# Single f32 gate and up product in every tile, and another order of the stages ahead of the expert tiles

### What is the reference?

```python
x = x + layernorm(attn(layernorm(x)))         # attn: DFT over the sequence, 64 of 512 frequencies kept,
x = x + layernorm(ffn(layernorm(x)))          #   softmax over them of Re(q * conj(k)), times v, back, w_out
# ffn, x: (8 x 512, 128), 8 experts, 2 of them for each token
top_vals, top_idx = top_k(x @ router_w, 2)
importance = softmax(top_vals)
gate = silu(einsum('th,ehf->etf', x, w1))     # h 128, f 256
up = einsum('th,ehf->etf', x, w3)
expert_out = einsum('etf,efh->eth', gate * up, w2)
out = einsum('te,eth->th', combine, expert_out)
```

### What was edited?

Gate and up are one f32 product in all 87 tiles; the tiles w13h, w13l, xh and xl and all operations that write them are gone. The load of w13 is issued later, the first tokens' loads earlier. Moments of the first norm are taken for groups 2 and 3 apart. On TensorE the counts (`sums`) stand between the halves of a transform, scores, logits and fillers have other places, 24 fillers ahead of the first tile are gone and those ahead of the logits are 24 for each of two groups (before 20 for one). ScalarE does rows 0 and 1 of group 1's second norm and VectorE the other six (before four and four); the order on both changes with it.

```diff
-WAIT_START, WAIT_LOGITS, WAIT_SPREAD, WAIT_TURN, WAIT_TILES, WAIT_SUMS, WAIT_LAST = 125, 20, 11, 8, 24, 170, 48
+WAIT_START, WAIT_LOGITS, WAIT_SPREAD, WAIT_TURN, WAIT_SUMS, WAIT_LAST = 125, 24, 11, 8, 170, 48
...
-        BY_ACT = TG + TS
+        BY_ACT = TG + 2
...
             tokens_in(1)
+            tokens_in(2)
             sp.dma_start(back[:], back_in).then_inc(s_back, 16)
-            sp.dma_start(w13[:], w13_in).then_inc(s_w13, 16)
-            tokens_in(2)
+            tokens_in(3)
             sp.dma_start(xt[0][:, 0:TG * P], xt_in[:, 0:TG * P]).then_inc(s_xt0, 16)
-            tokens_in(3)
...
             zeros(1)
+            sp.dma_start(w13[:], w13_in).then_inc(s_w13, 16)
...
-            def high_of_w13(c):
-                part = slice(c * E * 2 * F // SPLITS, (c + 1) * E * 2 * F // SPLITS)
-                pool.wait_ge(s_w13, 16)
-                nc.gpsimd.tensor_copy(w13h[:, part], w13[:, part]).then_inc(s_w13h, 1)
-
-            def low_of_w13(c):
-                part = slice(c * E * 2 * F // SPLITS, (c + 1) * E * 2 * F // SPLITS)
-                pool.wait_ge(s_w13h, c + 1)
-                nc.gpsimd.tensor_tensor(w13l[:, part], w13[:, part], w13h[:, part].bitcast(F32), ALU.subtract).then_inc(s_w13l, 1)
...
-            high_of_w13(0)
-            high_of_w13(1)
-            pool.wait_ge(s_of, 1)
-            low_of_w13(0)
-            low_of_w13(1)
-            high_of_w13(2)
-            low_of_w13(2)
-            for c in range(POOL_LOW, SPLITS):
-                high_of_w13(c)
...
-            def high(j, k):
+            def whole(j, k):
 
                 act.wait_ge(s_xt, j + 1)
-                nc.scalar.activation(xh[:, k % 2, :], pb[k % 2][:, 0:P], ACT.Copy).then_inc(s_xh, 1)
-
-            def whole(j, k):
-
-                act.wait_ge(s_xt, j + 1)
-                nc.scalar.activation(xw[:, k % 2, :], pb[k % 2][:, 0:P], ACT.Copy).then_inc(s_xh, 1)
+                nc.scalar.activation(xw[:, k % 2, :], pb[k % 2][:, 0:P], ACT.Copy).then_inc(s_xw, 1)
 
...
             deviations1(group(1), 2)
-            norm1(1, 0, TS)
+            norm1(1, 0, 2)
+            router_out()
+            norm1(1, 2, TS)
             load_table(ACT.Exp)
             exponents(0)
-            router_out()
             spectrum(1)
             router_products_out()
+            load_table(ACT.Sqrt)
             of_out(0)
+            deviations1(group(2), 3)
             z_out(0)
-            load_table(ACT.Sqrt)
             squares2(0, 0)
             squares2(0, 1)
             deviations2(0)
             load_table(ACT.Exp)
             exponents(1)
-            load_table(ACT.Sqrt)
-            deviations1(slice(2 * TG, NT), 3)
 
             of_out(1)
             z_out(1)
+            load_table(ACT.Sqrt)
+            deviations1(group(3), 4)
+            spectrum(2)
+            deviations3(0)
             norm1(NG - 1, TS, TG)
-            deviations3(0)
-            spectrum(2)
             norm3(0, 0, 2)
             squares2(1, 0)
-            norm3(0, 2, TS)
             squares2(1, 1)
             deviations2(1)
             load_table(ACT.Exp)
             exponents(2)
-            norm3(0, TS, TG)
...
-            def low_of_w13(c):
-
-                part = slice(c * E * 2 * F // SPLITS, (c + 1) * E * 2 * F // SPLITS)
-                dve.wait_ge(s_w13h, c + 1)
-                V.tensor_tensor(w13l[:, part], w13[:, part], w13h[:, part].bitcast(F32), ALU.subtract).then_inc(s_w13lv, 1)
...
-            def low(j, k):
-                dve.wait_ge(s_xh, j + 1)
-                V.tensor_tensor(xl[:, k % 2, :], pb[k % 2][:, 0:P], xh[:, k % 2, :].bitcast(F32),
-                                ALU.subtract).then_inc(s_xl, 1)
...
             stats1(1)
             moments1(1, 2, 2)
+            stats1(2, 0, 2)
             scales1(1, 2, 2)
...
-            stats1(2)
+            stats1(2, 6, TG)
+            moments1(2, 3, 3)
+            stats1(3, 0, 2)
+            scales1(2, 3, 3)
+            stats1(3, 2, TS)
             filtered(1)
-            stats1(3)
+            stats1(3, TS, TG)
             largest(1)
             negated(1)
-            moments1(2, NG, 3)
+            moments1(3, NG, 4)
             for g in range(NB - 1):
                 f = g + 1
                 scales2(g)
...
-            norm3(1, TS, TG)
+            norm3(1, 2, TG)
...
             norm3(2, 0, TS)
...
-            low_of_w13(3)
-            hidden(6, 6)
-            low_of_w13(4)
-            low_of_w13(5)
+            ends_before(2)
             hidden(7, 7)
...
-                pe.wait_ge(s_xl, j + 1 - WHOLE)
-                out_, c = pb[2 + k % 2][:], k % 2
-                hi, lo = w13h[:, bass.ds(col, 2 * F)], w13l[:, bass.ds(col, 2 * F)]
-                T.matmul(out_, xh[:, c, :], hi, start=True, stop=False)
-                T.matmul(out_, xh[:, c, :], lo, start=False, stop=False)
-                T.matmul(out_, xl[:, c, :], hi, start=False, stop=True).then_inc(s_gu, 1)
-
-            def gate_up_whole(j, k, col):
-
-                pe.wait_ge(s_xh, j + 1)
+                pe.wait_ge(s_xw, j + 1)
                 T.matmul(pb[2 + k % 2][:], xw[:, k % 2, :], w13[:, bass.ds(col, 2 * F)], start=True, stop=True).then_inc(s_gu, 1)
 
...
-                    if not (last and k + AHEAD + 1 >= END):
-                        low(turn * STEP + k + AHEAD + 1, k + AHEAD + 1)
...
             centred_router()
+            pe.wait_ge(s_rwc, 1)
+            x_logits(0, 0, TS)
             pe.wait_ge(s_const, 3)
             scores(0)
             transform(1, 0)
+            router_products()
+            attention(0)
             transform(1, 1)
-            router_products()
             biases(1)
-            attention(0)
             pe.wait_ge(s_woutc, 2)
             pe.wait_ge(s_wr, 1 + SEQS)
             z_bias(0)
...
             projection(1, 1)
             tokens_out(0, 0)
             tokens_out(0, 1)
+            scores(1)
             y_logits(0)
-            x_logits(0, 0, 2)
-            scores(1)
-            x_logits(0, 2, TG)
+            x_logits(0, TS, TG)
             pe.wait_ge(s_const, 4)
             for f in (1, 2):
-                if f == 2:
-                    scores(f)
-                    keep_busy(WAIT_LOGITS, pb[5])
-                x_logits(f, 0, TS)
+                keep_busy(WAIT_LOGITS, pb[5])
                 z_bias(f)
                 attention(f)
                 keep_busy(WAIT_SPREAD, pb[5])
...
                 keep_busy(WAIT_TURN, pb[5])
                 spectra_out(f)
                 transform(f + 1, 0)
+                sums(f - 1, route_[:, 64:64 + E * BT[f - 1]], route_[:, 64 + E * MOST:64 + E * (MOST + BT[f - 1])])
                 transform(f + 1, 1)
-                sums(f - 1, route_[:, 64:64 + E * BT[f - 1]], route_[:, 64 + E * MOST:64 + E * (MOST + BT[f - 1])])
                 pe.wait_ge(s_zs, f + 1)
-                x_logits(f, TS, TG)
+                x_logits(f, 0, TS)
                 biases(f + 1)
                 projection(f + 1, 0)
                 projection(f + 1, 1)
                 tokens_out(f, 0)
                 tokens_out(f, 1)
+                scores(f + 1)
                 y_logits(f)
-            scores(3)
+                x_logits(f, TS, TG)
             pe.wait_ge(s_we, 16)
             pe.wait_ge(s_vw, NG)
             centred_outputs(0)
...
             attention(3)
             centred_outputs(2)
             turned_of(3)
-            keep_busy(WAIT_TURN, pb[0])
+            keep_busy(WAIT_TURN, pb[5])
             spectra_out(3)
             centred_outputs(3)
             tokens_out(3, 0)
             tokens_out(3, 1)
             y_logits(3)
+            pe.wait_ge(s_w2c, 1)
+            turned(0, 0, 0)
             x_logits(3, 0, TG)
+            pe.wait_ge(s_w13, 16)
+            pe.wait_ge(s_cols, 2)
+            first_columns(AHEAD + 1)
             pe.wait_ge(s_w2c, 2)
-            keep_busy(WAIT_TILES, pb[2])
+            gate_up(0, 0, column(0))
             pe.wait_ge(s_lg, NG)
-            turned(0, 0, 0)
             turned(1, 1, 0)
+            pe.wait_ge(s_w2c, 3)
+            gate_up(1, 1, column(1))
+            turned(2, 2, 0)
             def hidden_turned(j, k):
                 pe.wait_ge(s_h, j + 1)
                 for c in range(FC):
...
                 down(j, k, column(k))
 
             def first_products(j):
-                gate_up_whole(j + AHEAD, j + AHEAD, column(j + AHEAD))
+                if j == 2:
+                    n = E * BT[NB - 1]
+                    pe.wait_ge(s_ye, 2)
+                    sums(NB - 1, pb[7][:, P:P + n], pb[7][:, P + n:P + 2 * n])
+                gate_up(j + AHEAD, j + AHEAD, column(j + AHEAD))
                 next_column(j + AHEAD + 1, j + AHEAD + 1)
                 if j == 0:
-                    n = E * BT[NB - 1]
+                    pe.wait_ge(s_x1, NT - TS)
+                if j == 1:
                     pe.wait_ge(s_x1, NT)
```

(194 more changed lines are left out.)

### What did one profiled run look like?

One profiled execution on the slowest core, in us unless ns is written; L12 is line 12 of the kernel. 1 busy time (PEld: TensorE's weight loads), 2 busy tenths in 40 slices (PEclk: granted clock), 3 DMA queues, 4 the chain that ended last, 5 costly groups with the idle time before them and its releaser, 6 DMA issues.

```text
span 249.7 us, 6030 instructions
## 1 busy us (share of the span) xinstructions
PE 226.2 (91%) x1696; PEld 194.9 (78%) x1697; DVE 157.5 (63%) x632; ACT 161.3 (65%) x560; POOL 156.4 (63%) x177
## 2 busy tenths in 40 slices
PE   8879889899889998999999999999999999990791
PEld 8857778698785665888888878898989899880791
DVE  2877786596869897444444466776766644179034
ACT  5466733946792665777777777777777777790053
POOL 5597464677437777777777771177777777777000
PEclk9999858979985999999999999999999999996598
DMA  6999995111401244444444495333333331153655
GB/s 159 388 363 385 392 442 220 46 54 53 125 18 59 88 138 131 134 140 137 137 137 137 137 90 160 84 95 95 95 95 95 95 95 55 53 152 116 198 171 150
DMA packets 40873, 36.89 MB, mean 148 GB/s; under 512 B 8355, under 2 KB 37027, under 8 KB 40470
## 3 DMA queue, kind: packets, MB, share of 16 engines
q1 hardware_dynamic: 36528, 27.76, 36.1%
q0 software_dynamic: 4320, 8.89, 11.5%
q10 hardware_dynamic: 6, 0.01, 0.0%
HBM read 18.81 MB, written 17.83 MB: 147 GB/s over the span
## 4 chain that ended last, share of the span: by engine, by line
PE 69%; DVE 10%; ACT 8%; POOL 5%; issue 3%; DMA 3%; POOLq 0%; SPq 0%; DVEq 0%
PE pair L1908 15%; PE pair L1817 7%; PE pair L1818 7%; PE pair L1819 7%; PE pair L1902 7%; POOL yo L645 4%; PE pair L1714 4%; PE pair L1796 3%; PE pair L1661 3%; ACT squares L684 3%; PE pair L1727 2%; PE pair L1824 2%; PE pair L1768 2%; DMA x<-in_query 2%; DVE xn L1053 2%
## 5 line engine op out<-in xcount | busy, mean ns | idle before, releaser
L602 POOL DMA_INDIRECT xg<-xn,slots x64 | 62.6, 978 | 29.4 <-issue 17.4
L1908 PEld LDWEIGHTS pair<-w,hidt 128*128 128x128 f32 x348 | 50.2, 190 | 15.2 <-issue 10.0
L1908 PE MATMUL pair<-w,hidt 128*128 x348 | 54.9, 280 | 0.2 <-issue 0.2
L739 ACT ACTIVATE gate<-pair 128x256 f32<-128x256 f32 x87 | 33.4, 383 | 24.6 <-PE pair L1819 18.0
L1164 DVE TENSOR_TENSOR hid<-pair,gate 128x256 f32<-128x256 f32 x87 | 36.6, 421 | 16.6 <-ACT gate L739 16.2
L645 POOL DMA_INDIRECT yo<-fill,out_rows x39 | 37.9, 971 | 11.9 <-issue 9.5
L628 POOL DMA_INDIRECT yab<-yg,slots x32 | 30.3, 948 | 20.0 <-issue 20.0
L1159 DVE TENSOR_TENSOR xl<-pair,xh 128x128 fp32r<-128x128 f32 x76 | 22.1, 291 | 30.4 <-ACT xh L730 30.2
L1661 PE MATMUL pair<-ones 128*128 128x128 bf16 x433 | 32.2, 245 | 9.4 <-DMA yo<-fill,out_rows 8.0
L1661 PEld LDWEIGHTS pair<-ones 128*128 128x128 bf16 x433 | 30.5, 112 | 9.8 <-DMA yo<-fill,out_rows 8.1
L1817 PE MATMUL pair<-w13h,xh 128*128 x76 | 36.6, 482 | 0.6 <-DVE xl L1159 0.6
(11 more groups left out here) (203 smaller groups left out, 393.0 us busy)
## 6 DMA issues: line engine op xcount, KB each, us to landing
xe<-xg SPq DMA_DIRECT2D x22, 256.0 KB
xg<-zero SPq DMA_DIRECT2D x6, 512.0 KB, 9.2
yg<-ye SPq DMA_DIRECT2D x12, 256.0 KB
xg<-fill SPq DMA_DIRECT2D x1, 2600.0 KB, 15.6
w<-in_w SPq DMA_DIRECT2D x1, 2048.0 KB, 13.3
yab<-yo SPq DMA_DIRECT2D x4, 512.0 KB, 5.6
out_x<-x SPq DMA_DIRECT2D x7, 256.0 KB
x<-in_query SPq DMA_DIRECT2D x3, 512.0 KB, 11.6
```

The costliest lines, as they stand in the source:

```text
L602: pool.indirect_dma_start(out=xg[r], out_offset=bass.IndirectOffsetOnAxis(ap=slots[:, i, k:k + 1], axis=0), in_=xn2[:, k, 0:W if r == NB - ...
L739: nc.scalar.activation(gate[:, k % 2, :], pb[2 + k % 2][:, 0:F], ACT.Silu).then_inc(s_silu, 1)
L1908: ins = T.matmul(pb[6 + k % 2][:, 0:D], hidt[:, k % 2, c * P:(c + 1) * P], w2[:, bass.ds(col + c * D, D)], start=(c == 0), stop=(c == FC - 1))
```

### How long did it take before?

| | |
|---|---|
| time, median of 3 runs | 249.93 us (249.33 to 253.88) |
| profiled execution, its own time | 251.6 us |
| its span | 249.7 us |
| TensorE matmuls busy | 226.2 us, 91% |
| VectorE busy | 157.5 us, 63% |
| ScalarE busy | 161.3 us, 65% |
| GpSimd busy | 156.4 us, 63% |
| mean granted clock of TensorE | 0.934 |
| granted clock from 30 to 40 us | 0.55 |

### What did the forecast say?

TensorE's order of work was taken to set the pace from expert tile 0, GpSimd near the end. Loop loss 5.6 us, less 2.5 us on VectorE and 6.5 us in the head, is -3.4 us: 249.9 becomes 246.5 us, range 241 to 253.

### Faster or slower?

Run time went up by 5.2%.

The change makes the kernel slower: 263.24 us (median of 4 runs, 260.69 to 263.52) against 249.72 us (now four runs), a ratio of 1.052 with an interval of 1.044 to 1.061. All ratios here compare runs that lie within 1.5% of the fastest of their kernel, so a ratio can differ from that of the medians of all runs.

What follows compares the result with a forecast made beforehand.

Steps and rivals of the forecast that it cites:

- The f32 form adds 0.15 us to each tile: Expert tiles on TensorE: the single f32 product lengthens a tile by 0.12 to 0.16 us, 0.15 us by estimate.
- Only tiles 11 to 47 count: Expert loop: only these 37 tiles' added time reaches the end, 37 x 0.15 = 5.6 us later.
- 2.5 us that VectorE gives back: Wait chain from 82 to 98 us: five w13l operations go, 3.0 us, less 0.5 us for two more norm rows.
- The 18 us: End of the kernel: GpSimd works until 230.9 us, TensorE's tiles finish by 212.7 us; another 6 us on TensorE fits.
- all 76 tiles: Expert loop from the twelfth tile on: the forecast held that not all 76 tiles' added time reaches the end.
- The net of 3.1 us: Expert loop: the 5.6 us loss of tiles 11 to 47 less the 2.5 us gain on VectorE.
- 2 us for the fillers: Ahead of the first expert tile on TensorE: removing 24 filler matmuls gains 2 us.
- 2.5 us for the moments per group: Head: TensorE waits for shifts of groups 2 and 3 taken together; moments per group gain 2.5 us.
- 2 us for the other waits: Head: the other waits, with what the clock then regains, give 2 us.
- The clock: TensorE's granted clock, 0.55 from 30 to 40 us and 0.66 from 70 to 80 us, regains some as waits go.
- The other side: Slower case: head gives only 1 or 2 us, loop's 5.6 us stay, 254 us; slower by over 2% had 0.12.
- The new order only trades one wait for another: Head: waits are only exchanged, or the clock falls as before; 254 us, no chance of its own given.

### Why was the prediction wrong?

The prediction was 246.5 us (241 to 253), and the kernel takes 263.2 us. The main cause is the head: the last group's spectra start 10.3 us later than before (78.0 and 67.6 us), where the prediction had the moments and the waits of the head gain 4.5 us. Two places in the order of the engines' work make most of it. With the logits of group 0's first half put back behind the scores, and the deviations of group 3 taken on ScalarE where they were, the ratio goes from 1.052 to 1.012, 4.0% or 10 us (252.6 us). In the profiled executions the loss adds up as 10.3 us to the last group's spectra, 2.2 us regained from there to the first expert product, and 3.5 us lost from that product to GpSimd's first late gather, which comes about 11.5 us late.

1. **The f32 form adds 0.15 us to each tile.** Right in kind, a little high in size. Tiles start every 1.63 us, in all turns; in the kernel before they start every 1.52 us on average from 98 to 211 us, so it is 0.11 us more. The Trainium skill, FP8 and Floating Point Precision, section TensorE Precision Notes, says that a true f32 matmul goes through the array in four passes; the trace fits that, as the f32 product of 512 columns takes 0.86 us a tile, while the fp32r ones of the same size start 0.23 to 0.34 us apart, about 0.8 us for all three.

2. **Only tiles 11 to 47 count, 5.6 us, less 2.5 us that VectorE gives back**, as GpSimd has 18 us of work left when TensorE ends. That GpSimd covers the later tiles is right: it needs 68.2 us from its first late gather to its last scatter, before 68.4 us, and TensorE now ends 11.6 us ahead of it (230.5 against 242.1 us). The 18 us were misread: the last down products of the kernel before start at 212.8 us and take 1.4 us, so TensorE ended at 214.2 us, 16.7 us ahead. With the f32 product alone the kernel takes 255.1 us, 1.8% or 4.5 us more, not the 10 us of all 76 tiles. The net of 3.1 us was nearly met (3.5 us from the first product to the gather), but with two errors that cancel, which is luck. From the first product to the thirteenth tile's the changed kernel takes 23.0 us, before 23.2, so 0.2 us came back and not 2.5; from there to the gather it loses 3.7 us and not 5.6.

3. **"2 us for the fillers, 2.5 us for the moments per group, and 2 us for the other waits."** The fillers' term held: from group 3's spectra to the first product it is 5.1 us, before 7.4 us, of which the 24 fillers took 1.6 us. The other 4.5 us are the step that failed, in sign: up to group 3's spectra the head loses 10.3 us. The estimate named waits of the kernel before and took for granted that the new order removes them. It was never asked of each moved item what it itself waits for. Half of group 0's logits went ahead of the scores in TensorE's queue, and their turned tokens are asked for behind 3.4 MB of other loads: they land at 18.0 us, while TensorE is there at 14.8 us. That wait is 3.3 us where TensorE idled 1.5 us for the scores' operand before, the logits themselves come first as well, the clock is 0.50 until 30 us, and group 0's spectra come 8.6 us late. With these logits back in their place the ratio falls from 1.052 to 1.037.

4. **Moments per group, counted as a gain of 2.5 us.** They came with a new place for the deviations of group 3 on ScalarE, behind group 1's spectra and a table load. Before, one activation took groups 2 and 3 together, early; VectorE's reciprocal waited for nothing. Now it waits 2.71 us in the middle of the steps that make the counts, and TensorE 4.41 us for the counts. With the early logits already put back, taking these deviations with their table load ahead of group 1's output brought 2.5% more, about 6 us. The sums between the transform's halves, which show the wait, are not its cause: back behind the second half they leave 3.5 us of it. They brought 0.5% by the times, within the noise; two pairs of single executions point to 2 to 3 us. The load itself is 1.28 us in every trace here. The Trainium skill, ScalarE: Activation LUTs, section What ACT_TABLE_LOAD costs, has about 1283 ns for the load and about 1380 ns of drain on top; the first agrees, the second is not there, since the next activation starts 0.01 us after the load (41.39 us).

5. **The clock.** The prediction took the clock's low stretches of before (0.55 and 0.66) as something to regain. They were regained, 0.98 from 30 to 40 us and 1.00 from 70 to 80 us, and others came in their place: 0.50 from 20 to 30 us, 0.71 from 40 to 50 us. The mean is 0.938, before 0.934. An idle 3.3 us was followed by 12 us at 0.50. How much of the loss is clock and how much waiting is not shown: with the first wait filled by matmuls nobody reads, the clock fell all the same, 5 us later.

   A third place may cost too. The change asks for the tables in `back` behind the tokens of group 2. With logits, deviations and sums all where they were before, the median of 11 runs is 254.8 us, 1.6% above the kernel before, and they spread from 248.8 to 258.7 us. In the profiled one of them TensorE waited 1.0 us for `back`, and the clock was 0.50 from 18 to 28 us. No run put this load alone back into its place.

6. **The other side.** "The new order only trades one wait for another" was named as the way to be slower, and it is what happened. But it was priced at 254 us, since it let the head gain 1 to 2 us at worst. A trade of waits has no such floor: here both new waits (3.3 and 4.4 us) were longer than any that TensorE had in the head before (1.5 us), and low clock stood behind both.

### What carries over to other kernels?

When a piece of work moves forward in an in-order queue, ask what its own last operand is and when it lands; everything behind it waits for that too. Follow an activation that moves to whoever reads it: here 0.28 us of ScalarE's time, behind a table load, held VectorE for 2.7 us and TensorE for 4.4 us. A load moved forward to cure a wait can move the wait to the load that it passes, so look at who else is served by that queue.

### What did the runs show of the hardware?

- Long stretches at half clock stand behind short waits of TensorE. In the changed kernel an idle 3.3 us was followed by about 12 us at 0.50, and a second one of 4.4 us by about 10 us more (44 to 54 us). With the first wait filled with matmuls the clock fell all the same, 5 us later, after waits of 0.2 to 0.4 us each, and stayed low for 7 us. Which idle time tips it can't be told from these runs: with the logits and the deviations back in their places, waits of 1.4, 0.6 and 0.3 us between 14 and 21 us left it at 1.00 until after 36 us, and with the sums back in place too, waits of 1.0 and 1.5 us between 13 and 17 us were followed by 10 us at 0.50.
- From 6.5 to 19.6 us the loads of the changed kernel move at 309 to 333 GB/s, and 512 KB asked for at 9.0 us behind the others landed at 18.0 us; the same load asked for at 4.0 us was no longer what TensorE waited for at 17.4 us.
